# Moving the eight row scatters of each iteration to earlier slots of GpSimd's order

## The chip, the cores and the metric

The kernel runs on one core of a Trainium2 chip. The metric is the device time of one execution in microseconds (us). The core has TensorE (PE, with its weight loads shown apart as PEld), VectorE (DVE), ScalarE (ACT), GpSimd (POOL) and SyncE (SP), each with its own instruction stream; they are ordered among each other only by semaphores.

## What is computed

Sixteen sequences of 512 rows with 256 features go through one transformer layer. Attention looks only at 39 fixed offsets backwards (0 to 32, and 48 to 384), has a gate and an output projection, and is followed by a layer norm. A router then picks two of eight experts per row, each expert takes at most 1024 rows in order of arrival, and a second layer norm ends it. Cut to what matters:

```python
x = layernorm(x + attention(x))          # 16 heads, 39 offsets, sigmoid gate, Wout
logits = relu(x @ rw1 + rb1) @ rw2 + rb2
vals, ids = top_k(logits, 2); probs = softmax(vals)
pos = running count of each expert's rows; keep = pos < 1024
disp[ids, pos] = x * keep                # the scatter
eo = relu(disp @ ew1 + eb1) @ ew2 + eb2
x = layernorm(x + sum_k probs_k * keep_k * eo[ids_k, pos_k])
```

## The kernel before

Three stages follow each other: `attention`, which also holds the first layer norm, the router and the scatter of rows to the experts' table `disp` in DRAM; `experts`; and `combine`. A barrier stands between them. Only `attention` is touched.

`attention` is a software pipeline over the 16 sequences. Iterations run from -2 to 17. Each has 16 slots, and `SLOTS_OF` says which parts of which stages stand in a slot. `AHEAD` says which sequence a stage works on in iteration `it`: `split` and `feat` on `it+2`, `proj` and `maxp` on `it+1`, `outp` and `rout` on `it-1`, `rank` on `it-2`. Iterations 2 to 13 are a loop whose body holds two iterations, the others are written out. Every engine builds its own instruction order from the same table (`run_iterations`): TensorE does a part in its slot, the other engines one slot later unless `LATER` says otherwise; within a slot the order is that of the table. An engine works strictly through its own list.

The work of the attention itself does not stand in `SLOTS_OF` but in tables of six "pairs" k: scores (TensorE, `SCORES_AT`), exponentials (ScalarE, lines 789 and 790, `EXP_AT`), the split of the probabilities into two fp16 halves (line 394, one half on VectorE and one on GpSimd, `SPLIT_AT`), and values (TensorE, line 622, `VALUES_AT`). Pairs 0 and 1 are the far offsets, pairs 2 to 5 the near ones. `values` of a pair waits for both splits (`plo_dve`, `plo_pool`). On GpSimd the splits stand at the head of slots 1, 2, 6, 9, 12 and 14. Pair 3 is split in slot 9 and used by TensorE in slot 10; pair 4 in 12 and 13; pair 5 in 14 and 15.

Around the middle of an iteration the chain is: TensorE's output projection (`outp` w), VectorE's residual and statistics, GpSimd's four small instructions of the layer norm (lines 1071 to 1076, slot 7), ScalarE's normalisation and fp16 copy (853, 858), VectorE's low half (977). Beside it TensorE computes row maxima of the next sequence in `maxp` near0 to near3 (lines 678, 688; 66 matmuls for each half, with as many weight loads, of 16 rows by 16 to 64 columns) and far0, far1 (698, 706); VectorE reduces each of them (952, 956) before its PSUM bank is free. Then follow router projections `rout` h0 to h3 (line 546, matmuls of 512 columns), `values` of pair 4 between h1 and h2, and `values` of pair 5 behind h3.

The scatter is part s0 to s3 of `rank`. Each part issues two indirect DMAs (line 1093) from GpSimd, 128 rows of 1,056 bytes each; the first waits for `sidx_ready` (slots of the rows, VectorE, slot 6 of the same iteration), `yh_ready` and `yl_ready` of its sequence, all of them long past or set in slot 6. Who waits for the scatters: VectorE in `rank` c of the next iteration (before it overwrites `sidx`), ScalarE in `outp` y two sequences later, and the barrier at the end of the stage.

Of the kernel before, what the change touches and what calls it, by code (L numbers as in the profile page):

```python
# [53 lines left out]
SLOTS_OF = {  # L54
    0: [("proj", "qk0"), ("gate", "den1"), ("gate", "inv1")], 1: [("proj", "qk1"), ("gate", "mul")], 2: [("proj", "vg0")],
# [6 lines left out]
}  # L62
AHEAD = {"split": 2, "feat": 2, "proj": 1, "maxp": 1, "gate0": 0, "gate": -1, "outp": -1, "rout": -1, "rank": -2}

# [1557 lines left out]
```

## Time and profile before

| | us |
|---|---|
| median of 3 runs | 2108.64 |
| lowest and highest | 2101.45, 2115.46 |
| the profiled execution, device time | 2101.45 |
| its span, first to last instruction | 2099.7 |
| PE busy / POOL busy | 1552.7 / 704.5 |
| attention stage, to the end of the last scatter | about 1624 |

A busy share is an average over stages with different limits. The rows that follow are from one execution. In a timeline row "idle before" stands in brackets with what ended it; "issue" there means that the engine waited for nothing that the profile shows.

### The profile page before, as it was taken

To read this page: it belongs to the slowest core of one execution; us is meant where nothing else is said; L and a number is where in the kernel's file an instruction comes from. 1 tells how busy PE (TensorE), PEld (TensorE's weight loads), DVE (VectorE), ACT (ScalarE), POOL (GpSimd) and SP (SyncE) were. 2 spreads that over 40 slices of the span, in tenths; PEclk is the share of its full clock that TensorE was granted. 3 is DMA by queue.
4 is the path that set the end of the run, shared out by engine and by line. 5 is a ranking of instruction groups with operands and counts; after the bars stand their busy time and mean duration, and the time that the engine had idled before them with its cause. 6 is when DMAs were issued, how large, how long until landed. Compare 5 with 4: busy or idle time off the path is not lost. (4 is left out here: it accounts for less than half of the span.)

```text
span 2099.7 us, 76230 instructions
## 1 busy us (share of the span) xinstructions
PE 1552.7 (74%) x33280; PEld 1040.8 (50%) x33280; DVE 959.7 (46%) x1925; ACT 906.0 (43%) x1544; POOL 704.5 (34%) x654
## 2 busy tenths in 40 slices
PE   0455787878778787887878787888864799999900
PEld 0234555555554555555555555555542467667700
DVE  4213445454544545445445545544552455555322
ACT  1232353534435353444436354433443565565323
POOL 4221322433334243333335343333433032332332
PEclk9665777868777786867778687767776899999955
DMA  2384523534342443525243352514210544443255
GB/s 82 64 200 137 108 72 77 120 95 99 84 99 76 84 103 80 113 67 110 60 94 86 78 107 68 113 40 102 58 32 15 162 89 102 94 91 89 31 142 188
DMA packets 238550, 194.80 MB, mean 93 GB/s; under 512 B 66847, under 2 KB 231727, under 8 KB 238080
## 3 DMA queue, kind: packets, MB, share of 16 engines
q1 hardware_dynamic: 222896, 175.11, 34.6%
q0 software_dynamic: 15360, 15.10, 4.5%
q8 instruction: 266, 4.36, 0.9%
q14 instruction: 28, 0.23, 0.0%
HBM read 98.07 MB, written 86.18 MB: 88 GB/s over the span
## 5 line engine op out<-in xcount | busy, mean ns | idle before, releaser
L394 POOL TENSOR_TENSOR p<-p 128x512 f16<-128x512 f32 x96 | 129.5, 1349 | 467.0 <-ACT p L790 466.9
L804 ACT COPY featT<-gp 128x1024 f16<-128x1024 f16 x96 | 93.5, 1034 | 350.0 <-PE gp L539 350.0
L394 DVE TENSOR_TENSOR p<-p 128x512 f16<-128x512 f32 x96 | 95.1, 990 | 292.3 <-ACT p L790 288.5
L546 PE MATMUL gp<-featT,wr 128*128 128x512 f16 x768 | 206.6, 430 | 23.9 <-DVE mT L945 16.9
L622 PE MATMUL o<-v_near,p 128*32 128x34 f16 (+1 forms) x6144 | 173.0, 185 | 52.5 <-issue 49.4
L622 PEld LDWEIGHTS o<-v_near,p 128*32 128x32 f16 x6144 | 159.2, 99 | 76.2 <-issue 72.9
L1093 POOL DMA_INDIRECT disp<-y,sidx x128 | 174.7, 1365 | 52.4 <-issue 37.9
L1385 PE MATMUL up<-rowsT,w 128*128 128x512 f16 x768 | 172.6, 386 | 8.8 <-DVE w L1462 5.3
L1347 POOL DMA_INDIRECT xln<-y,place x64 | 104.7, 1636 | 218.4 <-DVE y L1489 177.8
L1399 PE MATMUL dn<-w,h 128*128 128x256 f16 x1536 | 170.1, 273 | 0.0
L789 ACT ACTIVATE p<-st 128x512 f16<-128x512 f32 x192 | 116.7, 608 | 106.8 <-PE st L590 102.5
L1399 PEld LDWEIGHTS dn<-w,h 128*128 128x128 f16 x1536 | 149.7, 98 | 17.3
L546 PEld LDWEIGHTS gp<-featT,wr 128*128 128x128 f16 x768 | 79.2, 108 | 134.5 <-issue 52.3
L1446 ACT ACTIVATE h<-up,b 128x512 f16<-128x512 f32 x128 | 88.1, 688 | 130.1 <-PE up L1385 71.8
L874 ACT ACTIVATE hid<-gp,br 128x512 f16<-128x512 f32 x128 | 88.9, 695 | 111.9 <-PE gp L546 82.7
L1080 POOL TENSOR_TENSOR x<-xin,x 128x1024 f16<-128x1024 f32 x16 | 34.0, 2126 | 275.9 <-ACT x L811 275.9
L1385 PEld LDWEIGHTS up<-rowsT,w 128*128 128x128 f16 x768 | 75.9, 99 | 99.7 <-issue 11.1
L1501 DVE TENSOR_TENSOR h<-h 128x512 f16<-128x512 f32 x128 | 88.6, 693 | 69.5 <-ACT h L1447 69.4
L546 PE MATMUL gp<-wout,featT 128*128 128x256 f16 x384 | 81.9, 409 | 50.4 <-ACT featT L804 50.4
L790 ACT ACTIVATE p<-st 128x512 f32<-128x512 f32 x192 | 118.1, 615 | 0.0
L546 PE MATMUL gp<-featT,wqk 128*128 128x512 f16 x384 | 111.1, 458 | 1.5 <-ACT featT L804 1.2
L984 DVE TENSOR_TENSOR hid<-rows,hid 128x512 f16<-128x512 f32 x128 | 89.3, 725 | 47.9 <-ACT rows L875 26.5
(173 smaller groups left out, 2895.2 us busy)
## 6 DMA issues: line engine op xcount, KB each, us to landing
qk_dram<-qk SPq DMA_DIRECT2D x64, 256.0 KB, 2.5
v_near<-vs SPq DMA_DIRECT2D x224, 66.0 KB
qs<-qk_dram SPq DMA_DIRECT2D x96, 128.0 KB, 4.6
ks<-qk_dram SPq DMA_DIRECT2D x96, 128.0 KB, 7.6
o_dram<-o_far SPq DMA_DIRECT2D x64, 136.0 KB, 5.9
o_back<-o_dram SPq DMA_DIRECT2D x16, 544.0 KB, 4.2
v_dram<-vs SPq DMA_DIRECT2D x16, 528.0 KB
v_far<-v_dram SPq DMA_DIRECT2D x64, 132.0 KB
```

Source lines behind the costliest of these rows:

```text
L394: engine.tensor_tensor(p16[:, b, 1, :], p32[:, b, :], p16[:, b, 0, :], ALU.subtract).then_inc(is_split, 1)
L546: last = nc.tensor.matmul(dst, lhs(a, c), rhs(b, c), start=(k == 0), stop=(k == len(todo) - 1))
L622: last = nc.tensor.matmul(dst[quad, :, 2 * z + e, 0:cols.stop - cols.start], p16[:, 2 * (k % 2) + e, a, c:c + BLOCK], v[:, :, 2 * z + e, c ...
L789: nc.scalar.activation(p16[:, b, 0, :], bank[:, :], ACT.Exp)
L790: nc.scalar.activation(p32[:, b, :], bank[:, :], ACT.Exp).then_inc(exp_ready, 1)
L804: gp_done(nc.scalar.copy(featT[:, i, :, :].rearrange("f c t -> f (c t)"), bank[:, :].bitcast(F16)), n, stage, PART_OF_T[stage], i)
L874: nc.scalar.activation(hid16[:, 0, ht, :], bank[:, :], ACT.Relu, bias=br1[:, ht:ht + 1], scale=1.0 / WS)
L984: nc.vector.tensor_tensor(hid16[:, 1, ht, :], rows32[:, ht % 4, :], hid16[:, 0, ht, :], ALU.subtract).then_inc(hid_lo, 1)
L1093: nc.gpsimd.indirect_dma_start(out=disp[:, :], out_offset=bass.IndirectOffsetOnAxis(ap=sidx[:, t, k:k + 1], axis=0), in_=y16[n.par][:, t, ...
L1347: nc.gpsimd.indirect_dma_start(out=xln[:, :], out_offset=bass.IndirectOffsetOnAxis(ap=place[:, gr, t:t + 1], axis=0), in_=y[:, gr, t, :], ...
L1385: last = nc.tensor.matmul(up[h % 4][:, :], w1[e.par][:, a, c, P * h:P * (h + 1)], rowsT[:, gr, b, c, :], start=(k == 0), stop=(k == 5))
L1399: last = nc.tensor.matmul(dn[u][:, D * (t % 2):D * (t % 2 + 1)], h16[:, gr, a, h, P * t:P * (t + 1)], w2[e.par][:, b, h, :], start=(k == 0 ...
```

## The change

One table is edited. The parts s0 and s1 of `rank` move from slot 11 to the end of slot 6, and s2 and s3 from slot 13 to the front of slot 7. GpSimd issues a part one slot later, so its indirect DMAs move from slots 12 and 14 to slots 7 and 8. In slot 7 they stand behind the four layer norm instructions; behind them comes the split of pair 3 in slot 9. No wait, buffer or other instruction changes, and since `rank` s parts own no PSUM unit, the order of banks stays.

```diff
-    6: [("outp", "w"), ("maxp", "near0")],
-    7: [("outp", "y"), ("maxp", "near1")], 8: [("maxp", "near2"), ("maxp", "near3")],
+    6: [("outp", "w"), ("maxp", "near0"), ("rank", "s0"), ("rank", "s1")],
+    7: [("rank", "s2"), ("rank", "s3"), ("outp", "y"), ("maxp", "near1")], 8: [("maxp", "near2"), ("maxp", "near3")],
     9: [("maxp", "far0")], 10: [("maxp", "far1"), ("rout", "t"), ("split", "x")],
-    11: [("maxp", "t"), ("rout", "h0"), ("rank", "s0"), ("rank", "s1")],
-    12: [("rout", "h1"), ("gate0", "den0"), ("gate0", "inv0")], 13: [("rout", "h2"), ("rank", "s2"), ("rank", "s3")], 14: [("rout", "h3")], 15: [("feat", "x")],
+    11: [("maxp", "t"), ("rout", "h0")],
+    12: [("rout", "h1"), ("gate0", "den0"), ("gate0", "inv0")], 13: [("rout", "h2")], 14: [("rout", "h3")], 15: [("feat", "x")],
```

## Rows read from the trace of the kernel before

**Rows 1.** The page, first line.
```profile
span 2099.7 us, 76230 instructions
```

**Rows 2.** Lines 1093 and 1076 by source: count, ns min/median/max, first and last start.
```profile
L1093 POOL DMA_INDIRECT disp<-y,sidx x128: 963/976/4296, 365.1 to 1622.8; - x128
...
L1076 POOL TENSOR_TENSOR nmr<-nmr,rstd x16: 198/198/206, 244.1 to 1585.4; 128x4 f32<-128x4 f32 x16
```

**Rows 3.** Timeline of GpSimd, iteration 6: start, duration, line [idle before].
```profile
706.32 0.20 POOL L1076 TENSOR_TENSOR nmr<-nmr,rstd 128x4 f32<-128x4 f32 x1 [0.18 <-POOL rstd L1074]
711.89 1.16 POOL L394 TENSOR_TENSOR p<-p 128x512 f16<-128x512 f32 x1 [5.37 <-ACT p L790]
...
734.70 4.19 POOL L1093 DMA_INDIRECT disp<-y,sidx  x1 [0.17 <-issue]
...
741.76 1.10 POOL L1093 DMA_INDIRECT disp<-y,sidx  x1 [0.30 <-issue]
742.87 1.18 POOL L394 TENSOR_TENSOR p<-p 128x512 f16<-128x512 f32 x1
...
748.51 0.97 POOL L1093 DMA_INDIRECT disp<-y,sidx  x1 [0.30 <-issue]
```

**Rows 4.** Timeline of VectorE, iteration 6.
```profile
709.79 1.23 DVE L977 TENSOR_TENSOR y<-y,y 128x1024 f16<-128x1024 f32 x1 [3.59 <-ACT y L858]
...
712.13 1.46 DVE L394 TENSOR_TENSOR p<-p 128x512 f16<-128x512 f32 x1
...
737.24 0.67 DVE L930 SCALAR_TENSOR_TENSOR og<-eg,ob 128x512 f32<-128x512 f32 x1
```

**Rows 5.** Timeline of TensorE, iteration 6, near units up to `values` of pair 3.
```profile
711.67 0.61 PE L678 MATMUL gp<-near_bias,sel 32*128 32x512 f16 x2 [3.29 <-DVE m_near L952]
712.21 0.74 PE L688 MATMUL gp<-ks,qs 16*32 16x64 f16 x64
...
716.50 0.40 PE L698 MATMUL gp<-far_bias,sel 32*128 32x256 f16 x2 [0.88 <-DVE m_near L952]
...
718.93 2.94 PE L622 MATMUL o<-v_near,p 128*32 128x34 f16 x96 [0.22 <-issue]
```

**Rows 6.** Timeline of TensorE, iteration 6, `values` of pair 4 to pair 5.
```profile
738.95 1.29 PE L622 MATMUL o<-v_near,p 128*32 128x34 f16 x49
740.43 0.29 PE L622 MATMUL o<-v_near,p 128*32 128x32 f16 x5 [0.19 <-issue]
...
743.37 1.03 PE L622 MATMUL o<-v_near,p 128*32 128x32 f16 x32 [0.49 <-issue]
...
751.77 2.33 PE L622 MATMUL o<-v_near,p 128*32 128x34 f16 x96
```

**Rows 7.** Timeline of TensorE, the same in iteration 1, which has no scatter.
```profile
278.31 2.33 PE L622 MATMUL o<-v_near,p 128*32 128x34 f16 x96
...
285.86 2.33 PE L622 MATMUL o<-v_near,p 128*32 128x34 f16 x96
```

**Rows 8.** That stretch in iterations 1, 6, 7: length; busy; then PEclk, DMA share, GB/s.
```profile
278.30:285.90 7.60, 7.60 (x123) 4.53 (x123) 6.86 (x7) 7.05 (x13) 1.64 (x1) 1.00 0.60 151
738.90:751.80 12.90, 10.85 (x122) 5.57 (x122) 6.17 (x7) 7.00 (x13) 8.59 (x8) 0.74 0.63 175
834.70:843.90 9.20, 8.13 (x121) 4.75 (x120) 4.66 (x7) 6.83 (x12) 6.39 (x7) 1.00 0.72 188
```

**Rows 9.** Timeline of GpSimd, iteration 15.
```profile
1533.25 1.15 POOL L394 TENSOR_TENSOR p<-p 128x512 f16<-128x512 f32 x1 [5.27 <-ACT p L790]
...
1549.35 0.97 POOL L1093 DMA_INDIRECT disp<-y,sidx  x1 [0.30 <-issue]
```

**Rows 10.** Timeline of TensorE, iteration 15, `values` of pairs 3 and 4.
```profile
1534.51 2.72 PE L622 MATMUL o<-v_near,p 128*32 128x34 f16 x96 [7.28 <-issue]
...
1548.98 1.38 PE L622 MATMUL o<-v_near,p 128*32 128x34 f16 x46
1550.83 1.30 PE L622 MATMUL o<-v_near,p 128*32 128x32 f16 x50 [0.47 <-issue]
```

## The prediction

> **What bounds the kernel now.** I read the page first for the span [rows 1], then the scatter by its source line, then the timelines of GpSimd, VectorE and TensorE over one iteration in the middle (iteration 6), and last the same places in iterations that differ from it. The chain of waits on the page covers only the last 3% of the span and is of no use here. The reader is to see three things.
>
> First, in the attention stage TensorE is on the path nearly everywhere: between `values` of pair 3 and the next output projection it mostly works, and where it waits, the other engine had itself waited for TensorE shortly before. So whatever delays TensorE's stream by 1 us in an iteration moves all that follows by about 1 us.
>
> Second, the middle of an iteration is not set by TensorE but by a chain. I count times from the end of the layer norm on GpSimd (706.52 in iteration 6, [rows 3]). VectorE's low half of y runs at +3.3 to +4.5 [rows 4], and only then do the reductions of the near units free banks; so near2 starts at +5.15, far0 at +9.98, `values` of pair 3 at +12.41 [rows 5]. That last figure lies between 12.05 and 13.2 in the thirteen iterations 2 to 14. TensorE idles 3.3, 1.4 and 0.9 us in this stretch. GpSimd idles 5.37 us and then splits pair 3 by +6.53 [rows 3], 5.9 us before TensorE needs it.
>
> Third, `values` of pair 4 is disturbed where the scatters are. It is 96 matmuls of 32 columns with 96 weight loads. Iteration 1 has no scatter yet, and there it takes 2.33 us in one piece [rows 7]. In iteration 6, 49 matmuls run cleanly, then TensorE gets about 15 matmuls in four bursts, with gaps of "issue" between them, until 743.37, and then runs the last 32 cleanly [rows 6]. The fourth scatter's issue ended at 742.86 [rows 3]. In iteration 15 the same: a clean start, a gap, and the resumption at 1550.83 [rows 10], 0.51 us behind the end of the last scatter at 1550.32 [rows 9]. The stretches that I looked at all resume 0.4 to 0.7 us behind a scatter. I read it so: while GpSimd builds the DMAs of a scatter, TensorE's instructions reach it at some 30 in 2.6 us (15 matmuls and 15 loads from 740.7 to 743.37), about 11 per us, instead of the 80 per us of a clean `values`; some 75 queued instructions cover the first 1.8 us. For matmuls of 512 columns 11 per us is about enough, for small ones it is not.
>
> **The change part by part.** It adds and removes no instruction. It moves 8 scatters per iteration.
>
> *What is gained at the old place.* From `values` of pair 4 to `values` of pair 5 the stretch takes 7.6 us without scatters, 12.9 in iteration 6 and 9.2 in iteration 7 [rows 8]; the thirteen iterations lie between 9.1 and 13.1. Part is the gaps (2.65 us in iteration 6), part the clock of TensorE: 1.00 in iterations 1 and 7, 0.74 in iteration 6, where it fell from 2.4 to 1.2 GHz behind the gaps. I take the mean of the two kinds, (12.9 + 9.2)/2 - 7.6 = 3.5 us gained per iteration; the bounds are 1.6 and 5.3. The split of pair 5, 0.6 us late today, has cover: TensorE uses it at 751.77 [rows 6], so nothing is gained there.
>
> *What GpSimd takes at the new place.* A scatter costs 0.976 us [rows 2] with 0.30 between two [rows 3]. The first of an iteration takes 4.19 today, from 734.70 to 738.89. That is 0.98 behind the end of VectorE's line 930 at 737.91 [rows 3, 4], which closes a run of instructions with two inputs from SBUF; the real work is 0.98 and the rest a block. At the new place VectorE has two such instructions, 1.23 and 0.7 us [rows 4]. So 0.2 + 8 x 0.98 + 7 x 0.30 = 10.1 us, and about 0.9 of block: the last scatter ends at +11. The bounds are +10.1 and, if the first is blocked as long as today (3.2), +14. The Trainium skill (page "SBUF — State Buffer", section "Who interferes with whom") says that only the port pair shared by VectorE and GpSimd causes contention, and that whoever issues first holds it. For the first scatter the trace agrees (it ended 0.98 us behind VectorE).
>
> *What that costs the split of pair 3.* It then runs from +11.2 to +12.3, against a need at +12.4. By GpSimd's time alone TensorE would lose nothing (bound from below), or 2.9 us with the scatters ending at +14, since the split would end at +15.3. In iteration 15 there are no near units to cover it: `values` of pair 3 starts 6.5 us behind the layer norm [rows 10], and the split ended 0.1 us before that [rows 9]. There the full 6 us are lost, about 5 net of the gaps that vanish.
>
> *What it costs TensorE.* This is the term that decides, and the trace of before shows it only at another place. Between +0.4 and +11.5 TensorE has near1, near2, near3 and far0 to do, 3 x 132 + 264 = 660 small instructions. At 11 per us, with some 35 queued, it gets to about 155 by +11.5: near1 and a small piece of near2. The rest of near2 takes about 1.1 us more at full supply, to +12.6. From the end of near2 the known chain follows: 0.9 until the bank is free, near3 1.3, 0.9, far0 2.2, 0.2, in all 5.5 us [rows 5] (VectorE's split of pair 3 lies outside it by then). So `values` of pair 3 starts at +18.1 instead of about +12.6: 5.5 us later. Its bounds: with all of near2 done when the scatters end at +10.1, it starts at +16.1 (3.5 later); with scatters to +14 at +21 (8.5 later); and with no starvation at all the bound is 0.
>
> *What else moves.* The waits of the scatter are met: `sidx_ready` is set before VectorE's `outp` w, thus before the layer norm. VectorE's and ScalarE's waits for landed scatters become easier. Behind the scatters on GpSimd is only the split of pair 3. On the DMA engines they fall beside the store of y and the load of the residual, which nobody needs for half an iteration. SP's order is untouched. The last two iterations do not change: GpSimd has nothing else between there.
>
> *The sum.* Iterations 2 to 14 have near units and scatters, 13 of them: 13 x (5.5 - 3.5) = +26 us. Iteration 15: +5. Together +31 us on the profiled execution of 2101.45 us (span 2099.7, [rows 1]), so 2132. The median of the runs shown is 7 us above that execution; for a median I take 2108.64 + 31 = 2140.
>
> **The rivals.**
>
> *Starvation stays behind (faster).* TensorE's small matmuls at the new place are not starved, because the gaps need what else goes on at the old place, such as the store and reload of v (the stretch has a DMA share of 0.63, [rows 8]), or because TensorE's idle time takes them up. Then GpSimd ends just in time, and 13 x -3.5 + 5 = -40 us: 2068. For it: TensorE has 5.6 us of idle in the stretch, and the split of pair 3 fits within 0.1 us. Against it: iteration 15 has no move of v, and its gaps are there too [rows 9, 10]; and 660 instructions are far more than the idle time could feed at 11 per us. It decides from a supply of about 55 per us upwards. The same page and section of the Trainium skill states that TensorE waits on no other engine's SBUF port; by that rule alone this rival holds. The gaps [rows 6] show a stall of another kind, which that rule does not forbid.
>
> *The split becomes the wait (no change).* TensorE is not starved, but the first scatter is blocked as long as today. Pair 3 is ready at +15.3, 2.9 us late: 13 x (2.9 - 3.5) + 8 = 0 us: 2109. For it: blocks of about 3 us occur in all thirteen iterations 2 to 14. Against: the run of VectorE instructions that causes them is not there.
>
> *Both at once (slower still).* Starved until +14: 13 x (8.5 - 3.5) + 8 = +73 us: 2182.
>
> **How the numbers follow.** Starved with the scatters ending near +11, the forecast: 0.6, with its own range 2110 to 2165 (3.5 to 7.5 us of delay against 1.6 to 5.3 of gain, not all at their worst). Not starved: 0.2. The split alone: 0.1. Both at once: 0.1. A measurement of this kernel can tell about 1% (21 us) from no change. Below 2087.5 lies the first rival with a small part of the others, 0.22; within 1%, up to 2129.7, the second rival and the low quarter of the forecast, 0.27; above it the rest, 0.51. The range reaches into the first rival down to 2070 and up to the last at 2182; that leaves out some 0.17.
>
> **What the changed profile would show.** If I am right: `values` of pair 4 takes 2.3 us in one piece, and the stretch up to pair 5 about 7.6; the eight scatters follow the layer norm at once and end at +11, none of them over 2.2 us; near1 and near2 on TensorE are broken into bursts with "issue" before them, near2 ends at about +12.6, and `values` of pair 3 starts near +18 with its split long done. If near2 still runs in one piece at +5.15, the first rival holds; if `values` of pair 3 waits for GpSimd's split, the second. The forecast would be wrong above all if the supply of small matmuls beside a scatter were not 11 per us there, and next if the gain at the old place were paid back by TensorE's clock later in the iteration.

## The result, and the profile after it

The changed kernel took 2139.74 us, median of 4 runs (2138.3 to 2147.07), against 2109.34 us before (4 runs beside them, 2101.45 to 2115.46). The ratio is 1.0153, 95% interval 1.0112 to 1.0195: slower by 1.5%, about 32 us. The same kernel measured again later, in more rounds, gave 2153.12 us against 2120.56 us, 1.0152 (1.0117 to 1.0186).

The two profiled executions lie further apart than the medians: 2101.45 us before (the fastest of its runs) and 2154.59 us after (15 us above the median of the four runs, of which it is not one). So 53 us are to be found in these two traces, of which about 32 are typical.

The page of the changed kernel, its first line, the line of the engines and that of the scatter (busy us, mean ns of one, idle before):

```profile
span 2152.9 us, 76230 instructions
...
PE 1557.9 (72%) x33280; PEld 1048.6 (49%) x33280; DVE 961.3 (45%) x1925; ACT 907.2 (42%) x1544; POOL 673.1 (31%) x654
...
L1093 POOL DMA_INDIRECT disp<-y,sidx x128 | 137.6, 1075 | 65.3 <-issue 48.9
```

A scatter takes 1.08 us on average, and before it was 174.7 / 128 = 1.37 on its page: the long block of the first one at the old place [rows 2, 3] is gone. The time went elsewhere. Timeline of GpSimd in iteration 6, which answers to [rows 3] (start, duration, line, idle before); the layer norm ends at 721.41:

```profile
721.21 0.20 POOL L1076 TENSOR_TENSOR nmr<-nmr,rstd 128x4 f32<-128x4 f32 x1 [0.18 <-POOL rstd L1074]
722.32 1.10 POOL L1093 DMA_INDIRECT disp<-y,sidx  x1 [0.92 <-issue]
...
725.01 1.73 POOL L1093 DMA_INDIRECT disp<-y,sidx  x1 [0.30 <-issue]
...
732.16 0.97 POOL L1093 DMA_INDIRECT disp<-y,sidx  x1 [0.30 <-issue]
733.13 1.19 POOL L394 TENSOR_TENSOR p<-p 128x512 f16<-128x512 f32 x1
```

The scatters end at +11.7 and the split of pair 3 at +12.9, all times again counted from the layer norm's end. TensorE in the same stretch, which answers to [rows 5]:

```profile
722.76 0.61 PE L678 MATMUL gp<-near_bias,sel 32*128 32x512 f16 x2
723.30 0.62 PE L688 MATMUL gp<-ks,qs 16*32 16x64 f16 x20
724.41 0.26 PE L688 MATMUL gp<-ks,qs 16*32 16x64 f16 x3 [0.49 <-issue]
...
728.35 0.27 PE L688 MATMUL gp<-ks,qs 16*32 16x64 f16 x4 [0.48 <-issue]
734.99 0.60 PE L678 MATMUL gp<-near_bias,sel 32*128 32x512 f16 x2 [6.37 <-DVE m_near L952]
735.53 0.74 PE L688 MATMUL gp<-ks,qs 16*32 16x64 f16 x64
...
741.79 2.19 PE L622 MATMUL o<-v_near,p 128*32 128x34 f16 x78 [0.22 <-issue]
```

near1 starts at once, goes on in bursts with "issue" between them, and the records of its 64 matmuls of keys and queries end at 728.62. (A near unit is 66 matmuls for both halves together, with their loads 132 instructions.) But near2 starts only at 734.99, because VectorE, which reads near1's banks, starts only at 734.24:

```profile
724.68 1.23 DVE L977 TENSOR_TENSOR y<-y,y 128x1024 f16<-128x1024 f32 x1 [3.58 <-issue]
734.24 1.29 DVE L952 TENSOR_REDUCE m_near<-gp 128x8 f16<-128x512 f32 x2 [8.34 <-remote]
735.45 0.68 DVE L394 TENSOR_TENSOR p<-p 128x512 f16<-128x512 f32 x1
736.31 1.29 DVE L952 TENSOR_REDUCE m_near<-gp 128x8 f16<-128x512 f32 x2 [0.18 <-PE gp L688]
```

VectorE was idle for 8.34 us before its reduction, and it starts 1.1 us behind the end of the last scatter (733.13). So near1 counts as done only at +12.8. The known chain follows, and `values` of pair 3 begins at 741.79, which is +20.4; before it was +12.4. "remote" stands where a wait ended with a semaphore signal that fits no recorded end of an instruction. The signal of near1's first bank is logged at 734.22, 0.02 us before VectorE starts and 5.6 us behind the recorded end of the matmul that gives it, so VectorE was not held by anything of its own. The end of a matmul in a record is modelled, so the trace does not tell whether the last matmuls of near1 ran at 728 or at 734; what the other engines see is 734.

Ten of the thirteen iterations 2 to 14 are of this late kind. In six of them near1's records end 4.3 to 6.4 us before VectorE starts, in the other four they last until +13.

The other three are of an early kind. near1 gets through between the first scatters, VectorE reads it at +7.0 to +9.2, and near2 is the unit that lasts until the scatters end. TensorE in iteration 4 (layer norm at 527.03, last scatter ended at +11.7, that is 538.8):

```profile
534.77 0.60 PE L678 MATMUL gp<-near_bias,sel 32*128 32x512 f16 x2 [2.96 <-DVE m_near L952]
535.31 0.54 PE L688 MATMUL gp<-ks,qs 16*32 16x64 f16 x40
...
539.88 0.32 PE L688 MATMUL gp<-ks,qs 16*32 16x64 f16 x11 [0.50 <-issue]
541.09 0.61 PE L678 MATMUL gp<-near_bias,sel 32*128 32x512 f16 x2 [0.90 <-DVE m_near L952]
...
545.84 2.19 PE L622 MATMUL o<-v_near,p 128*32 128x34 f16 x78 [0.23 <-issue]
```

Here `values` of pair 3 begins at +18.8. At the old place the disturbance is gone. Windows of the stretch from `values` of pair 4 to pair 5 in iteration 6, which answers to [rows 8] (length; busy of PE, PEld, DVE, ACT, POOL; clock, DMA share, GB/s):

```profile
764.00:771.60 7.60, 7.60 (x121) 4.49 (x120) 5.22 (x7) 6.84 (x12) 1.54 (x1) 1.00 0.58 140
```

7.6 us against 12.9, and the granted clock is 1.00 (2.4 GHz) against 0.74. Means over iterations 2 to 14: `values` of pair 3 starts at +12.6 before and +20.2 after; the rest of an iteration, up to the next layer norm, takes 80.2 before and 76.6 after; together 92.8 and 96.7. (The sum is the mean distance of two layer norms over iterations 2 to 13, as iteration 14 is shorter in both, 77.9 and 80.8; the rest is the sum less the mean start of `values` of pair 3.)

### The profile page after: what moved, and what is told of

Its sections match the earlier page's. It is cut to its first block and busy times, and to the rows that moved or that the text cites. A ratio compares the mean times of both kernels' runs of the same rounds, so it can differ in the third digit from the quotient of the medians.

```text
span 2152.9 us, 76230 instructions
## 1 busy us (share of the span) xinstructions
PE 1557.9 (72%) x33280; PEld 1048.6 (49%) x33280; DVE 961.3 (45%) x1925; ACT 907.2 (42%) x1544; POOL 673.1 (31%) x654
## 3 DMA queue, kind: packets, MB, share of 16 engines
q0 software_dynamic: 15360, 15.10, 4.4%
## 5 line engine op out<-in xcount | busy, mean ns | idle before, releaser
L394 POOL TENSOR_TENSOR p<-p 128x512 f16<-128x512 f32 x96 | 135.4, 1410 | 522.2 <-ACT p L790 522.1
L394 DVE TENSOR_TENSOR p<-p 128x512 f16<-128x512 f32 x96 | 85.4, 890 | 297.3 <-ACT p L790 297.1
L546 PE MATMUL gp<-featT,wr 128*128 128x512 f16 x768 | 195.5, 413 | 24.5 <-DVE mT L945 18.2
L622 PE MATMUL o<-v_near,p 128*32 128x34 f16 (+1 forms) x6144 | 161.5, 185 | 31.7 <-issue 29.2
L622 PEld LDWEIGHTS o<-v_near,p 128*32 128x32 f16 x6144 | 153.9, 99 | 50.1 <-issue 47.0
L1093 POOL DMA_INDIRECT disp<-y,sidx x128 | 137.6, 1075 | 65.3 <-issue 48.9
L952 DVE TENSOR_REDUCE m_near<-gp 128x8 f16<-128x512 f32 x128 | 81.9, 682 | 156.6 <-PE gp L688 96.3
L874 ACT ACTIVATE hid<-gp,br 128x512 f16<-128x512 f32 x128 | 88.8, 694 | 63.5 <-PE gp L546 60.4
```

The lines of the kernel that those rows point to most:

```text
L394: engine.tensor_tensor(p16[:, b, 1, :], p32[:, b, :], p16[:, b, 0, :], ALU.subtract).then_inc(is_split, 1)
L546: last = nc.tensor.matmul(dst, lhs(a, c), rhs(b, c), start=(k == 0), stop=(k == len(todo) - 1))
L622: last = nc.tensor.matmul(dst[quad, :, 2 * z + e, 0:cols.stop - cols.start], p16[:, 2 * (k % 2) + e, a, c:c + BLOCK], v[:, :, 2 * z + e, c ...
L874: nc.scalar.activation(hid16[:, 0, ht, :], bank[:, :], ACT.Relu, bias=br1[:, ht:ht + 1], scale=1.0 / WS)
L1093: nc.gpsimd.indirect_dma_start(out=disp[:, :], out_offset=bass.IndirectOffsetOnAxis(ap=sidx[:, t, k:k + 1], axis=0), in_=y16[n.par][:, t, ...
```

## The experiments

The theory (A): while GpSimd issues indirect DMAs, TensorE's small matmuls get through only slowly, so the scatters cost more or less by what they are put beside. Its rivals: GpSimd is merely busy and its split comes late (B); or the traffic of the scatters is in the way. In the diffs below, lines that are the same as in the changed kernel are left out. Where the real rows do not reach the experts, the expert stage gathers its rows by a fixed list, with the same number of rows. All of these runs are summed up in a table behind the first four.

**No scatter at all.**

```diff
-                    for k in range(2):
-                        nc.gpsimd.indirect_dma_start(out=disp[:, :], ..., in_=y16[n.par][:, t, :].bitcast(U32), ...)
+                    pass
```

(The waits for landed scatters on ScalarE, VectorE and GpSimd go with them.)

> The changed kernel with the 128 scatters left out (the experts' rows stay zero, and the experts add their results at fixed distinct rows instead of the rows that came with them, so the output is not the reference's). It prices all of the scatters at either place. My theory, that TensorE's small matmuls starve while GpSimd issues a scatter: `values` of pair 3 starts 12.4 to 13.2 us behind the layer norm again, `values` of pair 4 takes 2.33 us in one piece, and an iteration takes about 89 us instead of 92.8 before and 96.7 after: some 50 us below the time before, near 2060. Rival, that the gaps come from the place of the code and not from scatters: the gaps of about 0.7 us in the near units or in `values` of pair 4 stay, and the time is near that of before.

Measured: 2046.99 us (2043.6 to 2052.54), ratio 0.9672 (0.9627 to 0.9717). `values` of pair 3 starts at +12.55. So the scatters, whose rows nothing in this stage reads, cost some 67 us in the kernel before (its median beside these runs was 2114.03) and about 100 after the change. The old place was not free either. Not all of it is a slowed TensorE. Between the profiled executions of before and of this one lie 57.8 us. From the layer norm of iteration 2 to that of iteration 16 it is 1248.6 against 1204.5, so 44 us for 112 scatters, 0.4 us each. From that last layer norm to the experts' first matmul it is 52.3 against 40.8: there the last 16 scatters stand in the path with GpSimd's own time, 11.5 us. After the change the same two differences are 100 and 13 us.

**The same number of scatters with 32 B a row in place of 1,040.** (A row of `disp` has 1,040 B; the 1,056 of the description of the kernel is wrong.)

```diff
-                            out=disp[:, :], ...
-                            in_=y16[n.par][:, t, :].bitcast(U32), ...
+                            out=narrow[:, :], ...
+                            in_=y16[n.par][:, t, 0:16].bitcast(U32), ...
```

> The changed kernel with 32 instead of 1,040 bytes per row in each scatter, to a table of its own (the experts' rows stay zero and the experts add at fixed distinct rows, so the output is not the reference's). GpSimd issues the same 128 indirect DMAs of 128 rows, and 1/32 of the bytes move. If issuing starves TensorE: the bursts in near1 and near2 stay, `values` of pair 3 starts at +19 to +21, and the time is near 2140. Rival, that the bytes of the scatters starve TensorE: near1 in one piece, `values` of pair 3 near +13, time near 2060 to 2070.

Measured: 2155.15 us (2145.81 to 2157.7), 1.0167 (1.0114 to 1.0219), `values` of pair 3 at +20.0: as with all the bytes. By source, the scatter's line there (ns minimum, median, maximum; first and last start):

```profile
L1095 POOL DMA_INDIRECT narrow<-y,sidx x128: 964/972/1794, 335.9 to 1673.8; - x128
```

The median issue is 972 ns, as with 1,040 B a row (973). The bytes are not the cause: the software queue, which carries what GpSimd issues, moved 8.65 MB over the whole program here, 15.10 in the changed kernel and 8.39 without scatters.

**The rows by eight plain transfers on SP's queue.** They are issued behind the layer norm, for 15 of the 16 sequences.

```diff
+                        for t in range(TILES):
+                            for k in range(2):
+                                sync.dma_start(disp[P * (2 * t + k):P * (2 * t + k + 1), :], y16[m.par][:, t, :].bitcast(U32)).then_inc(scattered, 16)
```

> The changed kernel with the scatters replaced by plain DMAs of the same rows and bytes, 8 in each iteration, issued by SP behind the layer norm; GpSimd issues none (the experts' rows land at fixed places and the experts add at fixed distinct rows, so the output is not the reference's). If it is GpSimd's issue that starves TensorE: no bursts, `values` of pair 3 near +13 and the time near that of the run without scatters, plus what SP's eight issues of 0.5 us delay (under 10 us). Rival, that any DMA traffic of these bytes at this place starves it: bursts in near1, `values` of pair 3 near +19, time near 2140.

Measured: 2053.7 us (2052.64 to 2055.66), 0.9695 (0.9653 to 0.9738), `values` of pair 3 at +13.4. More traffic and hardly any loss: 7 us over the kernel without scatters. The plain transfers move 16.0 MB, since they also carry the rows for which an expert has no place; the scatters moved 6.7.

**GpSimd busy with plain work.** The first size was too large.

```diff
+                        nc.gpsimd.tensor_scalar(y16[n.par][:, t:t + 2, 0:2 * D], y16[n.par][:, t:t + 2, 0:2 * D], 1.0, None, ALU.mult)
```

> The changed kernel with each scatter replaced by one GpSimd arithmetic instruction of about 1 us on the same rows (the experts' rows stay zero and the experts add at fixed distinct rows, so the output is not the reference's). GpSimd is held as long as before, but issues no DMA. My theory (issuing the indirect DMA starves TensorE): near1 runs in one piece, `values` of pair 3 is at most 1 us later than without scatters, and the time is within 15 us of the run without scatters. Rival, that the late split of pair 3 is what costs: the time stays near 2140, and `values` of pair 3 waits for GpSimd's split.

Measured: 2246.44 us, 1.0616 (1.0562 to 1.067). An instruction took 2.86 us, not 1, so GpSimd was held for some 24 us, and the split of pair 3 became the wait (`values` at +26.4). The expectation of about 1 us an instruction was missed, and a split as late as that would be the wait by either theory. So a second run has a third of the elements:

```diff
+                        nc.gpsimd.tensor_scalar(y16[n.par][:, t, 0:352], y16[n.par][:, t, 0:352], 1.0, None, ALU.mult)
```

> Leaves the eight scatters out (the experts get cleared rows) and puts in the place of each one plain GpSimd instruction over 352 fp16 elements a partition, about 1 us long, so that GpSimd is held some 8 to 10 us after the layer norm as by the scatters, without an indirect DMA. Theory A (it is the issuing of indirect DMAs that thins TensorE's small matmuls): near1 ends by +7, values of pair 3 start at +12.5 to +13.5, a period of 89 to 90.5 us, in all 2045 to 2065. Theory B (GpSimd held is enough, by the late split of pair 3 or through what waits for GpSimd): values of pair 3 at +17 or later, a period of 94 or more, 2110 to 2150.

Measured: 2052.07 us (2049.62 to 2053.74), 0.9706 (0.9654 to 0.9759). Timeline of GpSimd (layer norm at 690.24), then of TensorE:

```profile
690.61 1.10 POOL L1094 TENSOR_SCALAR y<-y 128x352 f16<-128x352 f16 x1 [0.37 <-issue]
...
700.23 1.09 POOL L1094 TENSOR_SCALAR y<-y 128x352 f16<-128x352 f16 x1 [0.19 <-POOL y L1094]
701.66 1.16 POOL L394 TENSOR_TENSOR p<-p 128x512 f16<-128x512 f32 x1 [0.34 <-POOL y L1094]
```

```profile
695.40 0.61 PE L678 MATMUL gp<-near_bias,sel 32*128 32x512 f16 x2 [3.35 <-DVE m_near L952]
695.94 0.74 PE L688 MATMUL gp<-ks,qs 16*32 16x64 f16 x64
...
703.11 2.95 PE L622 MATMUL o<-v_near,p 128*32 128x34 f16 x96 [1.03 <-POOL p L394]
```

GpSimd is held until +11.1 and its split ends at +12.6, almost as in the changed kernel. Yet near2 and near3 run in one piece, near2 at its old time and near3 0.5 us earlier, and `values` waits 1.03 us for the split, with a start at +12.9. That is what a late split alone is worth, at most 1 us: theory B falls.

**Plain transfers on GpSimd's own queue.**

```diff
-                        nc.gpsimd.indirect_dma_start(out=disp[:, :], out_offset=..., in_=y16[n.par][:, t, :].bitcast(U32), ...)
+                        nc.gpsimd.dma_start(disp[P * (2 * t + k):P * (2 * t + k + 1), :], y16[n.par][:, t, :].bitcast(U32))
```

> The eight scatters at the new place become eight plain transfers of the same bytes (128 rows of 1,040 B to a fixed, contiguous target) on GpSimd's own queue; the rows don't reach their experts. Theory A1 (what thins TensorE's matmuls is the building of indirect descriptors by GpSimd): values of pair 3 at +12.5 to +13.8, a period of 89 to 91 us, 2045 to 2070. Theory A2 (any DMA that GpSimd issues does it): values of pair 3 at +17 or later, a period of 94 or more, 2110 to 2160.

Measured: 2060.94 us (2054.57 to 2065.05), 0.9775 (0.9729 to 0.982), `values` of pair 3 at +12.9. One row holds all eight:

```profile
696.88 4.35 POOL L1093 DMA_DIRECT2D disp<-y  x8 [0.63 <-issue]
```

TensorE beside it, near1:

```profile
696.86 0.39 PE L678 MATMUL gp<-near_bias,sel 32*128 32x512 f16 x2
697.18 0.84 PE L688 MATMUL gp<-ks,qs 16*32 16x64 f16 x64
```

They take 4.35 us together, and eight indirect ones take 10.8 from the first start to the last end, so they are over before near2 starts. The comparison is near1: its 64 matmuls run in one piece inside these 4.35 us. Four indirect ones, which are over at +6.6, delay `values` of pair 3 to +14.7 (the run with the first four moved, below). So it is not "any DMA from GpSimd"; it is the indirect ones. These plain transfers even move more, 17.0 MB against 6.7 of scatters.

**Indirect ones for 16 rows in place of 128.**

```diff
-   ap=sidx[:, t, k:k + 1] ... in_=y16[n.par][:, t, :]
+   ap=sidx[0:16, t, k:k + 1] ... in_=y16[n.par][0:16, t, :]
```

> Each of the eight scatters moves the rows of 16 partitions in place of 128 (seven eighths of the rows don't reach their experts). Theory A3 (the cost goes with the descriptors built): values of pair 3 at +12.5 to +14.5, a period of 89 to 91.5, 2045 to 2080, whether or not an issue is shorter than 0.97 us. Theory A4 (each issue has a fixed cost): values of pair 3 at +18 or later, a period of 95 or more, 2120 to 2160.

Measured: 2165.26 us (2162.54 to 2167.61), 1.0259 (1.0211 to 1.0307). By source, and VectorE's timeline of iteration 6 (layer norm at 727.06, last scatter's end at 738.03):

```profile
L1093 POOL DMA_INDIRECT disp<-y,sidx x128: 842/846/1892, 338.4 to 1679.6; - x128
```

```profile
739.70 1.29 DVE L952 TENSOR_REDUCE m_near<-gp 128x8 f16<-128x512 f32 x2 [8.14 <-remote]
```

With an eighth of the rows an issue takes 846 ns in place of 973, and the loss is all there. Most of an issue does not depend on its rows, and the loss is no smaller either. The ratio is larger than the changed kernel's, but not by anything in the iterations: from the layer norm of iteration 2 to that of iteration 16 it is 1304.8 us here and 1304.6 there. The excess lies between the end of the last scatter and the experts' first matmul, 23.4 us against 14.3; why the stages change over later there stays open. So neither the rows nor the bytes of an indirect DMA set the loss.

The runs so far, and three that follow, with the mean start of `values` of pair 3 (iterations 2 to 14), the sum and the rest as defined above, in us:

| kernel | ratio to before (95%) | values 3 | rest | sum |
|---|---|---|---|---|
| before | 1 | 12.6 | 80.2 | 92.8 |
| changed | 1.0153 (1.0112 to 1.0195) | 20.2 | 76.6 | 96.7 |
| changed, again | 1.0152 (1.0117 to 1.0186) | 19.4 | 77.0 | 96.4 |
| no scatter | 0.9672 (0.9627 to 0.9717) | 12.6 | 76.8 | 89.3 |
| 32 B a row | 1.0167 (1.0114 to 1.0219) | 20.0 | 76.2 | 96.2 |
| 16 rows each | 1.0259 (1.0211 to 1.0307) | 20.1 | 76.7 | 96.8 |
| plain, on SP | 0.9695 (0.9653 to 0.9738) | 13.4 | 77.0 | 90.4 |
| plain, on GpSimd | 0.9775 (0.9729 to 0.982) | 12.9 | 76.9 | 89.8 |
| GpSimd busy, 1.1 us each | 0.9706 (0.9654 to 0.9759) | 12.8 | 76.1 | 88.8 |
| behind the split of pair 3 | 1.028 (1.0225 to 1.0334) | 21.6 | 76.0 | 97.6 |
| first four moved | 1.0008 (0.9982 to 1.0033) | 14.7 | 79.4 | 94.1 |
| under 512-column matmuls | 0.9764 (0.9711 to 0.9817) | 12.7 | 77.2 | 89.9 |

**All eight behind the split of pair 3.**

```diff
-    6: [..., ("rank", "s0"), ("rank", "s1")],
-    7: [("rank", "s2"), ("rank", "s3"), ...], 8: [("maxp", "near2"), ("maxp", "near3")],
+    6: [...],
+    7: [...], 8: [("maxp", "near2"), ("maxp", "near3"), ("rank", "s0"), ("rank", "s1"), ("rank", "s2"), ("rank", "s3")],
```

> All eight scatters directly behind the split of pair 3 on GpSimd instead of ahead of it. Theory A (issuing starves whatever small matmuls run beside it): the split is no longer late (about +5.3 to +6.5), but the scatters now run from about +6.5 to +17, so near2, near3, far0 and the values of pair 3 are thin: values of pair 3 start at +16 to +19, a period of 94 to 97, 2110 to 2150, about as the changed kernel. Theory B (the late split of pair 3 was the cost): values of pair 3 at +12.5 to +13.5, a period near 90, 2050 to 2075.

Measured: 2173.16 us (2172.48 to 2174.55), 1.028, the slowest placing. GpSimd, then VectorE, in iteration 6 (layer norm at 727.03):

```profile
732.40 1.16 POOL L394 TENSOR_TENSOR p<-p 128x512 f16<-128x512 f32 x1 [5.37 <-ACT p L790]
733.73 1.36 POOL L1093 DMA_INDIRECT disp<-y,sidx  x1 [0.17 <-issue]
...
743.05 0.97 POOL L1093 DMA_INDIRECT disp<-y,sidx  x1 [0.30 <-issue]
```

```profile
734.02 1.27 DVE L952 TENSOR_REDUCE m_near<-gp 128x8 f16<-128x512 f32 x2
745.38 1.29 DVE L952 TENSOR_REDUCE m_near<-gp 128x8 f16<-128x512 f32 x2 [10.07 <-remote]
```

The split is done at +6.5, long before its need, near1 and near2 are clean, and now it is near3 that is seen as done only 1.4 us behind the last scatter (744.02). The expectation of A was +16 to +19 by a supply of 11 instructions per us; +21.6 is beyond it, and beyond 2110 to 2150 us too. The kind is right, the size was not: in all of the iterations 2 to 14, near3, on its way while the scatters run, is seen as done only 1.3 to 1.6 us behind the last of them.

**Only the first four moved.**

```diff
-    12: ..., 13: [("rout", "h2")], 14: ...
+    12: ..., 13: [("rout", "h2"), ("rank", "s2"), ("rank", "s3")], 14: ...
```

(and they leave slot 7.)

> Only the first four scatters at the new place, the last four where they were before. Theory A with a loss per scatter: near1 is delayed by half (values of pair 3 at +15.5 to +17), pair 4's values stay slow or the stretch behind them long in part (8.5 to 11 us), a period of 92 to 96, 2100 to 2140. A rival (the first scatters cost most, since they meet the first near units, and the last four add little): values of pair 3 at +19 or later.

Measured: 2117.02 us (2111.56 to 2123.36, 10 runs) against 2116.37, 1.0008: no change. `values` of pair 3 starts at +14.7, below the +15.5 to +17 expected: four scatters end at +6.6, and near1 is seen done by +5.5 to +8. The delay is 2.2 us for the first four and 5.4 more for the next. The four at the old place cost the rest of the iteration 79.4 - 76.8 = 2.6 us, outside the stretch between pairs 4 and 5, which is clean (7.55).

**A better place.** Under the router's blocks TensorE runs matmuls of 512 columns (twelve in 2.76 us at 722.02 in that trace) and needs few instructions per us. Four scatters wait for the transposes ahead of the first block, two follow the split of pair 4, two go ahead of the split of pair 5 and wait for `values` of pair 4; the split of x, which has cover until the next iteration's transposes, goes behind the third pair.

```diff
-    6: [..., ("rank", "s0"), ("rank", "s1")], 7: [("rank", "s2"), ("rank", "s3"), ...
+    10: [("maxp", "far1"), ("rout", "t"), ("split", "x"), ("rank", "s0"), ("rank", "s1")],
+    11: [("maxp", "t"), ("rout", "h0"), ("rank", "s2")],
+    12: [..., ("rank", "s3")],
+         ("pool", "gate", "mul"): 2, ("pool", "split", "x"): 3,
+                        if n.shift(1).in_range():
+                            full(pool, n.shift(1), "rout", "t", 1)
+                    if part == "s3" and n.shift(2).in_range():
+                        pool.wait_ge(pv_done, n.shift(2).at(UNIT_PAIRS, 5))
```

> All eight scatters kept, at places where TensorE runs 512-column matmuls: four behind the transposes ahead of the router's first block (waiting for them), two behind the split of pair 4, two ahead of the split of pair 5 (waiting for the values of pair 4), and the split of x behind the third pair of them. Theory A (few instructions per us are needed there, so thinned supply costs little): values of pair 3 at +12.5 to +13.5, pair 4 in 2.3 to 3.5 us, a period of 90 to 92, 2050 to 2085, faster than both kernels by 1 to 3%. The rival (an issued scatter costs TensorE some 0.6 us wherever it is put): a period of 93 to 95, 2100 to 2125.

Measured: 2063.76 us (2062.26 to 2067.47), 0.9764 (0.9711 to 0.9817), faster than both kernels. GpSimd in iteration 6 (layer norm at 692.3), then TensorE beside it:

```profile
715.71 1.10 POOL L1097 DMA_INDIRECT disp<-y,sidx  x1 [16.88 <-PE gp L539]
...
719.71 0.97 POOL L1097 DMA_INDIRECT disp<-y,sidx  x1 [0.30 <-issue]
720.70 3.27 POOL L394 TENSOR_TENSOR p<-p 128x512 f16<-128x512 f32 x1
...
725.42 0.98 POOL L1097 DMA_INDIRECT disp<-y,sidx  x1 [0.30 <-issue]
```

```profile
716.01 3.51 PE L546 MATMUL gp<-featT,wr 128*128 128x512 f16 x12 [0.26 <-issue]
...
724.71 1.68 PE L622 MATMUL o<-v_near,p 128*32 128x34 f16 x52
726.86 1.18 PE L622 MATMUL o<-v_near,p 128*32 128x32 f16 x44 [0.47 <-issue]
```

The router's twelve matmuls run in one row beside four scatters. The third pair of scatters still meets `values` of pair 4 (32 columns) with its second issue, and there the gap of 0.47 us is back: 3.2 us on average for that `values` in place of 2.33. Of the 67 us, 15 to 20 are left by the ratios. In the profiles 20.0 us are left, 10 of them in the iterations (1214.6 against 1204.5) and 13.6 behind the last layer norm, where the last 16 scatters stand in the path here too; elsewhere this run is 3.7 us the shorter one. The run moves the split of x and adds two waits as well; what these do by themselves was not tried. Once more, in more rounds:

> The version with the scatters under the 512-column matmuls once more, in more rounds: 2055 to 2070, a ratio of 0.973 to 0.981 to the kernel before. If the first result was drift of the chip: a ratio above 0.985.

Measured: 2065.49 us (2063.03 to 2068.13) against 2120.56, 0.9746 (0.9719 to 0.9774).

**The changed kernel once more.**

> The changed kernel once more, since its profiled execution lay 15 us above the median of its runs. If the medians are right and the profiled execution was an odd one: 2135 to 2150, a period of 95 to 96 and values of pair 3 at +18.5 to +19.5 in this profile. If the profiled execution was typical in its chain and other stages made up for it in the other runs: again +20 and 96 to 97 in the profile, 2140 to 2160.

Measured: 2153.12 us (2138.47 to 2157.85), six runs, 1.0152; in its profile `values` of pair 3 starts at +19.4 on average. Between the two expectations: the runs of this chip, before and after alike, were 11 to 13 us longer, and the chain differs in one thing. In this profile near1 gets through early in 8 of the 13 iterations, against 3 in the first; the early kind starts `values` of pair 3 at +18.7 and +18.6 on average, the late kind at +20.6 in both. Which kind an iteration is moves it by 2 us, and 5 of them a whole execution by some 9. In both profiles the kind goes with the start of near1: in iterations 2 to 13 it starts at +0.95 at the latest in all 9 early ones, beside the start of the first scatter (+0.84 to +1.11), and at +1.31 or later in all 15 late ones. Iteration 14 is early in both with +2.5 and +1.6, and with 16 rows each an iteration with +0.79 is late, so this is not the whole rule.

## Why the prediction was right, and where a term was off

The time, 2140, and the sign were right: measured 2139.74, within its range. That TensorE's small matmuls are held up beside the indirect DMAs is what the runs show. How they are held up, and by how much, was not right, and that the total came out to the microsecond is luck, as the sum below shows. The terms, in the order of the text:

- *Gain at the old place, 3.5 us per iteration.* Measured 3.8 in the stretch itself (11.4 before, 7.56 after), 3.6 over the rest of the iteration (80.2 - 76.6). The prediction took the mean of two iterations where that of all thirteen gives 3.8. At most 0.2 of it was paid back later in the iteration, by TensorE's clock or otherwise. The reading that the gaps came from the scatters is shown by the kernel without them, where `values` of pair 4 takes 2.33 us as well.
- *GpSimd at the new place: scatters end at +11, split +11.2 to +12.3.* Measured +11.7 and +12.9. The 0.92 us of issue before the first was taken as 0.2, and the third, not the first, was the one that was held (1.73 in iteration 6), beside VectorE's low half of y.
- *The split costs nothing itself.* Right in kind: with GpSimd held as long by plain work the start was +12.8 on average. Its price is about 0.2 us, net of the 0.5 us that near3 came earlier.
- *TensorE starved, 5.5 us per iteration.* This is the mis-sized term: 7.6 us in the first profile, 6.9 in the second. The step that failed is "at 11 per us ... near1 and a small piece of near2" by +11.5. That is what happens in the early kind only (near2 done at +13.2, `values` at +18.6, against +12.6 and +18.1 forecast). In the other 10 of 13 iterations near1 itself is not seen as done before +12.8, and near2, which was to lie half behind by then, had not begun. Three things stood wrong in the step. The 11 per us is a miscount: from 740.7 to 743.37 the kernel before has the three bursts below, 10 matmuls and 10 loads, which is 7.5 per us; the fifteen include the burst of 5 at 740.43 [rows 6]. With 7.5 the same sum gives, as an estimate, 118 instructions by +11.5, near1 done at +11.7 and `values` of pair 3 at +19.4, 6.8 us later. Then, no single rate is what the runs show: near1's records span 2.3 to 10.0 us in the first profile (1.0 to 1.3 before), which is 57 to 13 instructions per us. And a unit is not done when the last scatter is, but is seen as done 1.1 to 1.5 us later, even where its last record ended 4 to 6 us before.

```profile
741.17 0.29 PE L622 MATMUL o<-v_near,p 128*32 128x34 f16 x5 [0.46 <-issue]
741.89 0.27 PE L622 MATMUL o<-v_near,p 128*32 128x34 f16 x3 [0.42 <-issue]
742.64 0.23 PE L622 MATMUL o<-v_near,p 128*32 128x34 f16 x2 [0.49 <-issue]
```

- *Iteration 15, +5.* From its layer norm to the next, 62.7 us against 57.6: +5.1.
- *The sum.* By the terms as measured in the two profiled executions it is 13 x (7.6 - 3.8) + 5 = +54, and their difference is 53.1. The prediction had 31 for exactly this difference, 22 too little. By the medians the difference is 30 to 33. The profiled execution of before was the fastest of the four runs of its kernel, and the first one of after lay above all four of its own, so that the total of 2140 is better than the terms deserve. With the second profile's 6.9 the sum is still +45, and its layer norms of iterations 2 and 16 lie 52 us further apart than those of before. What a typical execution of the kernel before looks like was not profiled and stays open, and with it where the some 20 us between this sum and the medians go.

The rivals: *starvation stays behind* is refuted, near1's records span 2.3 us or more in place of 1.3 at most in each of the iterations 2 to 14. Beside it the prediction had weighed a rule of the Trainium skill (page "SBUF — State Buffer", section "Who interferes with whom"), that TensorE shares its SBUF port with no other engine. By that rule alone near1 and near2 would have run in one piece, and they did not. A wait for a port is not what the runs suggest either, as plain GpSimd work that reads and writes SBUF for as long left TensorE alone (0.9706); what holds the matmuls up inside the chip is not shown by any run here. *The split becomes the wait* was seen only where it was made so, with GpSimd held for 24 us. *Both at once* did not occur in this kernel, but a loss between the forecast's and its own came without such a block, when the scatters stood behind the split (+57 us against 31 and 73).

## What to carry to other kernels

An indirect DMA issued by GpSimd is not paid for on GpSimd alone. Where TensorE is the path and runs matmuls of 32 to 64 columns, one cost 0.4 us at the old place and 0.9 at the new (44 and 100 us for 112 of them); under the router's 512-column ones it was 0.1 (10 us). Behind the last layer norm, where little else is left to do, they cost GpSimd's own time. Before moving one, read what TensorE runs beside each slot, take the place with the fewest instructions per us, and gate it there with a wait on TensorE's own progress; an idle stretch of GpSimd is no sign of a good place. Fewer indirect DMAs should help more than smaller ones, as neither fewer bytes nor fewer rows changed the loss, and four in place of eight at the new place cost 2.2 us in place of 7.6; fewer but larger ones were not tried.

## What the runs showed of the hardware

- The loss goes with the indirect DMAs and not with their size. 32 B or 1,040 B a row: 972 and 973 ns an issue and +20.0 and +20.2. 16 or 128 rows: 846 and 973 ns, +20.1 and +20.2. Plain transfers of the rows, from GpSimd (0.54 us each) or from SP: +12.9 and +13.4.
- A unit of small matmuls that does not get through between the first scatters is seen as done by VectorE only behind the last of eight: 1.0 to 1.7 us behind its end in both profiles of the changed kernel and with the scatters behind the split, 1.7 to 2.7 with 16 rows each. Its matmul records may end up to 6.4 us before VectorE starts (iteration 12 of the changed kernel). The Trainium skill (page "Perfetto Trace Analysis", section "Summary: the profiler window per engine type") says that a matmul's reported end is an estimate and leaves out the way of its semaphore. The trace agrees with that in so far as the records end at 728.62, the signal is logged at 734.22 and the reader of their result starts at 734.24; whether the matmul or its signal was late is not settled by any run here.
- The fine structure within one sort of iteration was not expected: near1 is either seen as done at +6.2 to +9.9 or not before +12.8, and this alone decides 2 us an iteration. It goes with the start of near1, as told above; changing that start was not tried.
- VectorE's low half of y, a 1.23 us instruction with two inputs in SBUF, holds the issue of an indirect DMA and not that of a plain one. In the iterations 2 to 14 of the changed kernel the issue beside it takes 1.4 to 2.0 us, and those behind it 0.98; with 16 rows it is up to 1.9 beside 0.85. The plain transfers beside the same instruction take 0.54 us each, as their others.
